# GpSimd's record scatter and gathers in a graph network stack: loops over staged indices, or written out from resident arrays

### Which function is being tuned?

```
x = _layernorm(x + _L0_gnn_ref(...))          # one weighted segment sum
x = _layernorm(x + _L1_gnn_ref(x, edge_index))  # two normalised segment sums
# third layer, l = 0, 1, 2
ht = einsum('nd,rdo->nro', h, W_rel[l]);  msg = ht[src, etype]
h_rel = segment_sum(msg, dst) + h @ W_loop[l] + b_rel[l]
z = (h @ W_gat[l]).reshape(n, H, DH)
e = leaky_relu(sum(z * attn_l)[src] + sum(z * attn_r)[dst], 0.2)
ex = exp(e - segment_max(e, dst)[dst]);  alpha = ex / segment_sum(ex, dst)[dst]
h_gat = segment_sum(alpha * z[src], dst) + b_gat[l]
hc = concatenate([h_rel, h_gat]) @ W_fuse + b_fuse   # gated in layer 0
h = relu(hc)
x = _layernorm(x + _L3_gnn_ref(...))          # two graph convolutions
```

### What was edited?

Both of GpSimd's parts are written out: every column of the scatter and every tile of the gathers has its own indirect DMA in the program, with no loop and no register. The row numbers, and the records of the scatter, are read from the arrays in which DVE left them (`slot`, `rec`, `rel_row`) instead of small staging tiles. The copies into those tiles go, with the waits for the copies and for the gather that last used the tile. The waits for DVE's slots, for the scatter two groups back and for the ring's group stay.

```
-            def stage_put(i, k):
-                cols = bass.ds(i * (2 * G) + k * G, G)
-                nc.gpsimd.tensor_copy(index[k][0:EP, :], slot[:, cols]).then_inc(index_staged, 1)
-                nc.gpsimd.tensor_copy(put_rec[k][0:EP, :, :], rec[:, cols, :]).then_inc(index_staged, 1)
-                pool.wait_ge(index_staged, staged.add(2))
-                passed()
-                for g in range(G):
+            for group in range(RANKS):
+                k = group % 2
+                pool.wait_ge(slots_ready, group + 1)
+                if group >= 2:
+                    pool.wait_ge(put_done[k], group // 2 * (16 * G))
+                for c in range(group * G, (group + 1) * G):
                     nc.gpsimd.indirect_dma_start(
-                        out=records, out_offset=bass.IndirectOffsetOnAxis(ap=index[k][0:EP, g:g + 1], axis=0),
-                        in_=put_rec[k][0:EP, g, :], in_offset=None).then_inc(put_done[k], 16)
-            for k in HALVES:
-                pool.wait_ge(slots_ready, k + 1)
-                stage_put(0, k)
-            with pool.Fori(1, DEG_ITERS) as i:
...
+                        out=records, out_offset=bass.IndirectOffsetOnAxis(ap=slot[:, c:c + 1], axis=0),
+                        in_=rec[:, c, :], in_offset=None).then_inc(put_done[k], 16)
...
-                def stage_index(group, j):
-                    nc.gpsimd.tensor_copy(index[j][:, :], rows_of[:, bass.ds(group * G, G)]).then_inc(index_staged, 1)
-                    return staged.add()
-                def gather_round(i, first):
-                    for j in range(RING):
-                        ahead = (j + 1) % RING
...
-                            pool.wait_ge(gathered[ahead], i * (16 * G) + (before_p + (j + 1) // RING) * 16 * G)
-                        stage_index(i * RING + (j + 1), ahead)
-                        pool.wait_ge(group_done[j], i + (before_p + 1))
-                        pool.wait_ge(index_staged, here)
-                        for g in range(G):
-                            nc.gpsimd.indirect_dma_start(
-                                out=ring[j][:, g, 0:width], out_offset=None, in_=table,
-                                in_offset=bass.IndirectOffsetOnAxis(ap=index[j][:, g:g + 1], axis=0)).then_inc(gathered[j], 16)
...
-                with pool.Fori(first, ROUNDS) as i:
-                    gather_round(i, False)
+                for group in range(ROUNDS * RING):
+                    j = group % RING
+                    pool.wait_ge(group_done[j], before_p + group // RING + 1)
+                    for g in range(G):
+                        t = group * G + g
+                        nc.gpsimd.indirect_dma_start(
+                            out=ring[j][:, g, 0:width], out_offset=None, in_=table,
+                            in_offset=bass.IndirectOffsetOnAxis(ap=rows_of[:, t:t + 1], axis=0)).then_inc(gathered[j], 16)
```

More of the change, by code:

```diff
@@ L140, in gnn_stack @@
         HALF_RING = RING // 2 * G * (D + ZW)
-        index = [sb(f"index{j}", [P, G], u32) for j in range(RING)]
         onehot_all = sb("onehot", [P, 2, G, P])
@@ L217, in gnn_stack @@
         grouped = high_f[:, 4 * TILES:8 * TILES].rearrange("p (c f) -> p c f", f=4)
-        put_rec = [sb(f"put_rec{k}", [P, G, 4]) for k in range(2)]
         KEYS_IN_RING = 256
@@ L339, in gnn_stack @@
         slots_ready = sem("slots_ready")
-        put_staged = sem("put_staged")
         put_done = pair("put_done")
@@ L352, in gnn_stack @@
         group_done = [sem(f"group_done{j}") for j in range(RING)]
-        index_staged = sem("index_staged")
         onehot_ready = pair("onehot_ready")
@@ L395, in gnn_stack @@
         z_added = sem("z_added")
-        pool_passed = sem("pool_passed")
         sums_made, sums_turned, sums_back = sem("sums_made"), sem("sums_turned"), sem("sums_back")
@@ L617, in _ @@
         def _(pool):
-            def passed():
-                nc.gpsimd.sem_inc(pool_passed, 1)
             nc.gpsimd.iota(lane[:, :], [[1, P]], base=0, channel_multiplier=0, allow_small_or_imprecise_dtypes=True)
@@ L637, in _ @@
             pool.wait_ge(blank_stored, 16)
-            staged = Steps(index_staged)
-            def stage_put(i, k):
-                cols = bass.ds(i * (2 * G) + k * G, G)
-                nc.gpsimd.tensor_copy(index[k][0:EP, :], slot[:, cols]).then_inc(index_staged, 1)
-                nc.gpsimd.tensor_copy(put_rec[k][0:EP, :, :], rec[:, cols, :]).then_inc(index_staged, 1)
-                pool.wait_ge(index_staged, staged.add(2))
-                passed()
-                for g in range(G):
-                    nc.gpsimd.indirect_dma_start(
-                        out=records, out_offset=bass.IndirectOffsetOnAxis(ap=index[k][0:EP, g:g + 1], axis=0),
-                        in_=put_rec[k][0:EP, g, :], in_offset=None).then_inc(put_done[k], 16)
-            for k in HALVES:
-                pool.wait_ge(slots_ready, k + 1)
-                stage_put(0, k)
-            staged_first = staged.now
-            with pool.Fori(1, DEG_ITERS) as i:
[L656 to L664, removed]
+            for group in range(RANKS):
[4 more added lines that the diff above has]
+                for c in range(group * G, (group + 1) * G):
+                    nc.gpsimd.indirect_dma_start(
+                        out=records, out_offset=bass.IndirectOffsetOnAxis(ap=slot[:, c:c + 1], axis=0),
+                        in_=rec[:, c, :], in_offset=None).then_inc(put_done[k], 16)
             pool.wait_ge(item_done, ITEMS)
@@ L673, in _ @@
                 table, rows_of, width = relation_rows, rel_row, ROW
-                def stage_index(group, j):
-                    nc.gpsimd.tensor_copy(index[j][:, :], rows_of[:, bass.ds(group * G, G)]).then_inc(index_staged, 1)
-                    return staged.add()
-                def gather_round(i, first):
-                    for j in range(RING):
-                        ahead = (j + 1) % RING
-                        here = staged.now
-                        if before_p or not first or ahead == 0:
-                            pool.wait_ge(gathered[ahead], i * (16 * G) + (before_p + (j + 1) // RING) * 16 * G)
-                            passed()
-                        stage_index(i * RING + (j + 1), ahead)
-                        pool.wait_ge(group_done[j], i + (before_p + 1))
-                        passed()
-                        pool.wait_ge(index_staged, here)
-                        passed()
-                        for g in range(G):
-                            nc.gpsimd.indirect_dma_start(
-                                out=ring[j][:, g, 0:width], out_offset=None, in_=table,
-                                in_offset=bass.IndirectOffsetOnAxis(ap=index[j][:, g:g + 1], axis=0)).then_inc(gathered[j], 16)
@@ L698, in _ @@
                 for k in HALVES:
                     pool.wait_ge(rel_stored[k], 16 * TABLE_ROUNDS * (before_m // ROUNDS))
[L700 to L709, removed]
-                with pool.Fori(first, ROUNDS) as i:
-                    staged.now = i * RING + base
-                    gather_round(i, False)
@@ L713, in _ @@
-                staged.now = base + RING * ROUNDS
+                for group in range(ROUNDS * RING):
[6 more added lines that the diff above has]
+                            in_offset=bass.IndirectOffsetOnAxis(ap=rows_of[:, t:t + 1], axis=0)).then_inc(gathered[j], 16)
```

### Where does the old version spend its time?

How to read it: one execution, slowest core, us unless ns; L and a number is a source line. 1 busy time by engine, 2 the same in 40 slices (tenths; PEclk the granted TensorE clock), 3 DMA queues, 4 the chain that set the end, 5 groups by cost and what they waited for, 6 DMA issues and landing times. The chain is left out here.

```text
span 5143.1 us, 80447 instructions
## 1 busy us (share of the span) xinstructions
PE 3631.0 (71%) x22704; PEld 2390.6 (46%) x22705; DVE 2975.2 (58%) x4931; ACT 1551.2 (30%) x3116; POOL 1860.5 (36%) x1920
## 2 busy tenths in 40 slices
PE   6996115888888588777666658677666866666796
PEld 5664114555555344444444445454445444444343
DVE  7777976777778623456555546655555655554202
ACT  0110001456610122244344425344443534333000
POOL 4777881000000000000777720177770047774000
PEclk9999987999999799889787789877878978777898
DMA  2000001455555498569444429844444954443684
GB/s 57 3 3 3 2 10 38 118 144 155 160 181 179 145 320 287 199 251 381 131 123 127 125 38 358 316 123 126 125 120 147 380 201 125 126 127 72 234 263 153
DMA packets 374630, 793.97 MB, mean 154 GB/s; under 512 B 57810, under 2 KB 224560, under 8 KB 359473
## 3 DMA queue, kind: packets, MB, share of 16 engines
q1 hardware_dynamic: 279281, 585.75, 33.1%
q0 software_dynamic: 72704, 164.92, 13.1%
q10 hardware_dynamic: 22464, 40.90, 2.1%
HBM read 501.27 MB, written 289.67 MB: 154 GB/s over the span
## 5 line engine op out<-in xcount | busy, mean ns | idle before, releaser
L1253 PE MATMUL ps<-ring,onehot 128*128 128x260 f32 x2496 | 1060.7, 554 | 528.1 <-DVEq L1276 523.7
L694 POOL DMA_INDIRECT ring<-relation_rows,index x1248 | 1248.4, 1000 | 387.9 <-issue 337.1
L1859 DVE TENSOR_TENSOR agg<-agg,ps 128x260 f32 x1248 | 530.9, 425 | 571.5 <-PE ps L1253 411.3
L676 POOL COPY index<-rel_row 128x8 uint32 (+1 forms) x159 | 32.0, 201 | 2248.6 <-DMA relation_rows<-ring 1651.3
L1253 PEld LDWEIGHTS ps<-ring,onehot 128*128 128x128 f32 x2496 | 502.7, 248 | 554.9 <-issue 542.5
L647 POOL DMA_INDIRECT records<-put_rec,index x400 | 548.4, 1371 | 152.6 <-issue 107.7
L868 ACT ACTIVATE onehot<-lane,minus_local 128x128 f32<-128x128 f32 x1248 | 381.5, 388 | 673.1 <-DVEq L1276 672.7
L1229 PEld LDWEIGHTS ps<-er_top,member 128*128 128x128 bf16 x3744 | 337.8, 113 | 351.1 <-issue 196.9
L1109 PE MATMUL ps<-ring,hT 128*128 128x512 f32 (+1 forms) x1010 | 426.8, 573 | 76.0 <-DVEq L1276 76.0
L1060 PE MATMUL ps<-ring,onehot 128*128 128x256 f32 x1392 | 348.4, 396 | 74.8 <-issue 39.6
L1229 PE MATMUL ps<-er_top,member 128*128 x3744 | 310.5, 175 | 50.9 <-DVEq L1276 46.5
(11 more groups left out here) (356 smaller groups left out, 5361.1 us busy)
## 6 DMA issues: line engine op xcount, KB each, us to landing
relation_rows<-ring SPq DMA_DIRECT2D x78, 2048.0 KB, 7.8
adjacency<-agg SPq DMA_DIRECT2D x600, 128.0 KB, 1.9
ring<-adjacency SPq DMA_DIRECT2D x90, 832.0 KB, 4.7
ring<-adjacency SPq DMA_DIRECT2D x90, 768.0 KB, 4.9
member<-source_d SPq DMA_DIRECT2D x156, 256.0 KB, 3.7
onehot<-scatter_d SPq DMA_DIRECT2D x39, 1024.0 KB, 9.3
member<-member_d SPq DMA_DIRECT2D x156, 256.0 KB
agg<-adjacency SPq DMA_DIRECT2D x35, 832.0 KB, 4.9
```

Of the source, the lines that this page charges most:

```text
L694: nc.gpsimd.indirect_dma_start(out=ring[j][:, g, 0:width], out_offset=None, in_=table, in_offset=bass.IndirectOffsetOnAxis(ap=index[j][:, ...
L1253: nc.tensor.matmul(slot_ps, onehot[k][:, g, :], ring[j][:, g, :], start=True, stop=True).then_inc(z_sum, 1)
L1859: v.tensor_tensor(at, at, msg_ps[g % MSG_SLOTS], ALU.add).then_inc(z_added, 1)
```

### How fast was the old version?

| | us |
|---|---|
| median of 3 runs | 5138.78 (5135.97 to 5150.73) |
| profiled execution | 5144.98 |
| its span | 5143.1 |
| PE busy | 3631.0 (71%) |
| DVE busy | 2975.2 (58%) |
| GpSimd busy | 1860.5 (36%) |
| ACT busy | 1551.2 (30%) |

### What was expected?

GpSimd was taken to set the rate in the scatter and the three gather passes. Gains of 45 + 16 = 61 us, less a little for waits, gave 5138.8 - 59 = 5080 us, between 5045 and 5118.

### Faster or slower?

Faster: a run takes 0.84% less time than it did.

The changed kernel takes 5099.1 us (median of 4 runs, 5092.2 to 5105.2) where the kernel before takes 5140.4 us: a ratio of 0.9916, interval 0.9896 to 0.9936. The forecast was 5080 us.

What follows compares the result with a forecast made beforehand.

Steps and rivals of the forecast that it cites:

- first term: Scatter: its earlier end removes DVE's 45.0 us idle before L1602, where DVE needs the scattered records read back; 45 us gained.
- The cap: End of the scatter: of about 48 us taken off, only the 45 us that DVE idled can reach the end.
- the attribution: Scatter, between groups: 1.27 us holds index copy, record copy and their wait; the change leaves 0.30 us, taking off 0.97 us.
- The 48 us for the scatter: Scatter: 0.97 us taken off in each of 50 groups, about 48 us, with the indirect DMAs keeping their length.
- The gathers' term: Three gather passes: without 159 index copies and their waits, 1668 us becomes 1652 us by sums, 16 us gained.
- The way to the other side: GpSimd's 1648 written-out DMAs: code fetch stretches each pitch by 0.08 us, adding 132 us, for 5210 us; chance of slower 0.07.

### Why the prediction held in direction and range, and where its sum was off

The forecast was 5080 us, between 5045 and 5118 us: a gain of 59 us, where 41 us were measured.

**The main cause: the scatter ended 46.6 us earlier, and DVE's wait of 45.0 us for its records vanished.** This was the forecast's first term (45 us, the idle time of DVE, which needs the scattered records read back), and it was the right size: DVE reached the cast of the read-back records 44.8 us earlier. With the scatter changed alone the kernel took 5098.2 us against 5143.8 us, which is all of the gain of the whole change (5099.1 us against 5140.4 us).

**The cap held.** The forecast let no more than DVE's idle time reach the end. With a tenth of the scatter left out of the changed kernel, GpSimd was done 82 us earlier still, and DVE came to the records only 3.0 us earlier; the time was 5092.0 us against 5099.1 us, with intervals that overlap.

**What made the scatter shorter was named wrongly.** The forecast read the 1.27 us from the last DMA of a group to the first of the next as two copies and a wait for them. With the copies and the wait back in the written-out kernel that gap was 0.65 us, DVE waited 18.1 us and the time was 5120.4 us. With one semaphore increment added behind that wait the gap was 1.26 us again, DVE waited 45.1 us and the kernel took 5151.6 us (1.0007 of before, 0.9992 to 1.0021). So the copies and their wait were 0.35 us and the increment 0.62 us of the 0.97 us that a group lost. The loop and its registers cost nothing in the scatter: the kernel just described has neither there and spends the same 726.8 us in it. The step that failed is the attribution; this term came out right because the change removed the increment together with the copies, which the forecast did not know.

**The 48 us for the scatter hid two errors that cancelled, by luck.** The forecast took 0.97 us off each of 50 groups, and held the DMAs' length fixed. The scatter's gaps, copies included, shrank from 726.8 - 548.4 = 178.4 us to 680.5 - 558.9 = 121.6 us, by 57 us, as 18 of the 49 between groups were longer than 1.30 us, up to 3.59 us, where a quiet one of 1.27 us had been read. But its DMAs grew by 10.5 us, from 548.4 to 558.9 us. The rows fit with one reason for both: DVE's instructions that hold GpSimd up now meet a DMA where they met a copy or a gap before (the copy of the indices had a mean of 339 ns and takes 190 to 200 ns undisturbed). So the scatter shrank by 46.3 us, from 726.8 to 680.5 us, which is only just over the 45.0 us that DVE could give.

**The gathers' term was mis-sized: 16 us forecast, 9 us measured alone, 2.9 us in the pair of traces.** The forecast was a difference of two sums, 1668 and 1652 us for the three passes. The first held some 3 us of copies and idle time that lie ahead of the passes (1664.9 us by the timeline). The second took the gaps that remain as 0.30 us where they are 0.305 us, which is 6 us over 1248 of them, and held the DMAs' length fixed, where they took 4.1 us more at the same number and size. In a group with a copy the gap was 0.36 us, and it is 0.30 or 0.31 us without. So idle time and copies inside the passes shrank by 7.0 us, from 416.5 to 409.5 us, and the passes by 2.9 us. With the gathers changed alone the kernel took 5134.4 us against 5143.8 us (ratio 0.9983, 0.9973 to 0.9994), with 1654.6 us in the three passes. The DMAs' total differs by more than the gain from kernel to kernel: it is 1237.6 us in the kernel with the scatter changed alone, whose gathers are those of before and yet take 1657.0 us in three passes, and 1255.0 us in the changed kernel with one increment a group. Why is open.

**The rest of the miss is in a stretch whose code the change doesn't touch.** From DVE's cast of the read-back records to the first gather it took 7.3 us longer in the trace of the changed kernel. The dense passes that build the membership matrices, in it, took 466.0 us before, 472.2 us after, and between 468.2 and 476.4 us in the six kernels of the experiments, of which the one with the scatter of before took 470.7 us. So one pair of traces can't give 6 us there to the change. But the stretch as a whole took 1646.5 and 1646.4 us in the two kernels that scatter in a loop, and 1650.6 to 1660.8 us in the six whose scatter is written out. With one trace of each that may be chance; that writing the scatter out costs a few microseconds further on is not excluded, and no run settles it. Also open is whether the two halves of the change add up: their ratios multiply to 0.9899 x 0.9983 = 0.9882, and the changed kernel has 0.9916 (0.9896 to 0.9936), near the 0.9919 of the same kernel with one increment a group.

**The way to the other side did not come.** The forecast's strongest rival, at 5210 us, was that fetching code that runs once would stretch the pitch of every DMA of GpSimd by 0.08 us. One instruction queue moved 0.66 MB in 82 packets where it moved 0.57 MB in 70, but within a gather pass no gap between DMAs is above 0.31 us except behind its 32nd DMA and once its 40th, where GpSimd waits for DVE to give back the ring, and a gather's median went from 946 to 949 ns.

### What carries over to other kernels?

When two instructions are further apart on an engine's queue than the work between them, list everything in between, the instructions that the profile doesn't count as busy too: a wait, then an increment, then the work is slower than a wait that the work itself carries, if the engine stands idle until the event comes. Where the engine still has work in its queue, the same increment is free. Look for the same gap outside the loop before blaming the loop. What a shorter feeder is worth is read from the idle time of the engine that it feeds: 45.0 us of waiting gave 44.8 us, and another 82 us of feeder time gave 3 us. And a small term should be set against how much the untouched stretches of the kernel vary from trace to trace, here 10 us in the building of the membership matrices alone.

### What did the runs show of the hardware?

**An increment between a wait and a DMA costs 0.62 us on GpSimd when the engine is idle, and nothing when it has work queued.** The copy-to-DMA gap was 0.30 us without it and 0.91 us with it, where the increment came 0.86 us before the DMA and the engine had nothing else to do. In the changed kernel with one increment a group the gap between DMAs stayed at 0.30 us; there the increment came 10 us before the group's first DMA, with six or seven other DMAs still to start. An explanation fits that no run separates further: the Trainium skill, page "Perfetto Trace Analysis", section "DMA Instruction — SWDGE (GPSIMD)", says that such a DMA is decoded and pushed into a wait queue where it waits for its semaphores while the sequencer goes on, and the same page of the Trainium skill, section "Sequencer-only Instruction (DRAIN, etc)", that there the sequencer itself waits and decodes the next instruction only afterwards. With the increment holding the wait, the DMA's decoding would come after the event and not before it. These runs agree: 0.91 us with the increment, 0.30 us with the wait on the DMA itself, and 0.30 us where the sequencer was done 10 us ahead.

**DVE's large SBUF-to-SBUF instructions stop GpSimd's indirect DMAs, and its reductions don't.** The timeline of the changed kernel, DVE and GpSimd together:

```profile
697.89 1.19 POOL L637 DMA_INDIRECT records<-gat  x1 [0.30 <-issue]
699.01 1.83 DVE L1531 COPY hT<-x 128x3200 f32<-128x3200 f32 x1
699.38 2.51 POOL L637 DMA_INDIRECT records<-gat  x1 [0.30 <-issue]
700.87 3.49 DVE L1424 TENSOR_REDUCE stat<-hT 128x25 f32<-128x3200 f32 x1
702.19 1.19 POOL L637 DMA_INDIRECT records<-gat  x1 [0.30 <-issue]
703.69 1.19 POOL L637 DMA_INDIRECT records<-gat  x1 [0.30 <-issue]
704.39 0.46 DVE L1425 TENSOR_SCALAR stat<-stat 128x25 f32<-128x25 f32 x1
704.89 3.49 DVE L1426 TENSOR_TENSOR hT<-hT,stat 128x3200 f32<-128x3200 f32 x1
705.18 4.26 POOL L637 DMA_INDIRECT records<-gat  x1 [0.30 <-issue]
708.41 3.49 DVE L1427 TENSOR_TENSOR h<-hT 128x3200 f32<-128x3200 f32 x1
709.75 3.21 POOL L637 DMA_INDIRECT records<-gat  x1 [0.30 <-issue]
```

A DMA takes 1.19 us alone and beside the reduction; it takes 2.51 us beside the copy, and 4.26 and 3.21 us beside the two TENSOR_TENSOR instructions, each time ending about 1.06 us after DVE's instruction. In the whole scatter of this kernel no DMA that starts beside a reduction takes more than 1.20 us, and those that start beside the 125x1024 TENSOR_TENSOR instructions that compare two SBUF tiles take 2.20 us in the median. The Trainium skill, page "SBUF — State Buffer", section "Who interferes with whom", says that a DVE instruction with two SBUF inputs contends with a GpSimd instruction that reads SBUF, that a copy can, and that a reduction never does. This trace agrees on all three. The same section of the Trainium skill reports a test in which TENSOR_TENSOR did not stall a DMA issued by GpSimd; for these indirect DMAs, whose row numbers lie in SBUF, the measurement decides otherwise.
